# The last layer's eight maps: from every token through every map to 39 gathered blocks

### What is the reference?

```python
def _L1_ffn_ref(x, gate_w, W, atoms, expert_atom_weights, importance, mask_idx):
    TOP_K = 2                                   # of E = 8 experts, H = 512, NS = 4096
    xt = x.reshape(-1, H)
    logits = jnp.clip(xt @ gate_w.T, -50.0, 50.0)
    top_w, top_idx = jax.lax.top_k(logits, TOP_K)
    rw = jax.nn.softmax(top_w, axis=-1)
    deltas = jax.nn.softmax(expert_atom_weights, axis=-1) @ atoms
    weighted = deltas * jax.nn.sigmoid(importance)
    rows, cols = mask_idx // H, mask_idx % H
    vals = jnp.einsum('tk,tks->ts', rw, weighted[top_idx])
    xg = xt[:, cols]
    contrib = jax.ops.segment_sum((xg * vals).T, rows, num_segments=H)
    return (xt @ W.T + contrib.T).reshape(B, S, H)
...
x = x + tanh(g_xattn[0]) * _L0_xattn_ref(_layernorm(x), ...)   # rope on q and k
x = x + tanh(g_ffn[0]) * _L0_ffn_ref(_layernorm(x), ...)       # 16 experts, 4 a token
x = x + tanh(g_xattn[1]) * _L1_xattn_ref(_layernorm(x), ...)
x = x + tanh(g_ffn[1]) * _L1_ffn_ref(_layernorm(x), ...)
```

### Which lines change?

The masked products of all tokens with all eight maps are replaced by `routed_maps`: a token's normed row is written to DRAM; the router gives each token a place in the region of each of its two experts; a plan assigns an expert and a start to each of 39 steps (the most that 4096 entries in blocks of 128 can need; steps without rows work on padding rows). Each step gathers 128 rows, turns them, multiplies them in float32 with its expert's map, scales the rows and adds them to a copy of the residual in DRAM, one step's store after the one before has landed. At the end that copy is moved to the output. The maps are copied on chip from expert-innermost to expert-outermost order, half of the experts by ScalarE and half by VectorE. W is turned and written into the table at the start, where zeros were written. In the rope attention the rotation, and the two parts that follow it, each come one slot earlier.

```diff
 def rope_attention(...)
-    ROTATE_AT = {-12: 0, -11: 1, -8: 2, -7: 3}
-    HIGH_AT = {-11: 0, -10: 1, -7: 2, -6: 3}
-    LOW_AT = {-10: 0, -9: 1, -6: 2, -5: 3}
+    ROTATE_AT = {-13: 0, -12: 1, -9: 2, -8: 3}
+    HIGH_AT = {-12: 0, -11: 1, -8: 2, -7: 3}
+    LOW_AT = {-11: 0, -10: 1, -7: 2, -6: 3}
...
 def scatter_tables(...)       # sync
+            eng.dma_start(Wraw[:, :, :], W.rearrange("(r p) c -> p r c", p=P)).then_inc(w_in, 16)
...
-            for at in range(0, row, 4096):
-                w = min(4096, row - at)
-                eng.dma_start(flat[:, at:at + w], zeros[:, 0:w]).then_inc(zeroed, 16)
+            for k in range(KD):
+                eng.wait_ge(wide_ready, k + 1)
+                eng.dma_start(table[k * P * H:(k + 1) * P * H, :].rearrange("(p r) e -> p (r e)", p=P),
+                              wide[:, k].rearrange("p r e -> p (r e)")).then_inc(zeroed, 16)
...                            # scalar
+            for k in range(KD):
+                eng.wait_ge(w_turned, k + 1)
+                eng.activation(wide[:, k], wb[k % 3][:, :].unsqueeze(2).to_broadcast([P, H, E]), ACT.Copy).then_inc(wide_ready, 1)
...
+def routed_maps(nc, core, gate_w, table, out):
+    E, K = gate_w.shape[0], 2
+    BLOCK = P
+    NR = (T * K + E * (BLOCK - 1)) // BLOCK
...
+    XR, ENT, RING = 4, 6, 4
+    AHEAD = 2
...                            # sync
+            def entries(r):
+                ge(eng, y_sent, 16 * (r - ENT + 1))
+                at = eng.value_load(plan_i[0:1, 1, r:r + 1], min_val=0, max_val=PADS)
+                eng.dma_start(entry[:, r % ENT, :], slots[bass.ds(at, BLOCK), :]).then_inc(entry_in[r % ENT], 16)
...
+            for k in range(KD):
+                eng.dma_start(y_rows[k * 4 * P:(k + 1) * 4 * P, :].rearrange("(t p) d -> p t d", p=P),
+                              core.X[:, 4 * k:4 * k + 4, :]).then_inc(x_kept, 16)
+                for t in range(4 * k, 4 * k + 4):
+                    eng.wait_ge(xn_ready, t + 1)
+                    eng.dma_start(xn_rows[t * P:(t + 1) * P, :], xn[:, t % XR, :]).then_inc(xn_kept[t % XR], 16)
+                if k < 2:
+                    map_rows(k)
+            for k in range(2, KD):
+                eng.wait_ge(m_first, k - 1)
+                eng.wait_ge(m_second, k - 1)
+                map_rows(k)
+            eng.wait_ge(plan_known, 1)
+            eng.wait_ge(ent_sent, 16 * NT * K)
+            for r in range(NR):
+                entries(r)
+            eng.wait_ge(y_sent, 16 * NR)
...
+                eng.dma_start(of[rows, :], y_rows[rows, :]).then_inc(stored, 16)
...                            # gpsimd
+            def gather(r):
+                ge(eng, rows_turned, r - RING + 1)
+                eng.wait_ge(entry_in[r % ENT], 16 * (r // ENT + 1))
+                eng.indirect_dma_start(out=xg[:, r % RING, :], out_offset=None, in_=xn_rows,
...
+            def add_rows(r):
+                eng.wait_ge(y_scaled, r + 1)
+                ge(eng, y_sent, 16 * r)
+                eng.indirect_dma_start(
+                    out=y_rows, out_offset=bass.IndirectOffsetOnAxis(ap=entry[:, r % ENT, 1:2].bitcast(U32), axis=0),
+                    in_=ysb[:, r % RING, :], in_offset=None, compute_op=ALU.add).then_inc(y_sent, 16)
...
+            for r in range(-AHEAD, NR):
+                if r + AHEAD < NR:
+                    gather(r + AHEAD)
+                if r >= 0:
+                    add_rows(r)
...                            # tensor
+            def maps(r):
+                e = eng.value_load(plan_i[0:1, 0, r:r + 1], min_val=0, max_val=E - 1)
+                eng.wait_ge(rows_copied, r + 1)
+                ge(eng, y_scaled, r - 1)
+                for k in range(KD):
+                    m = eng.matmul(Y[r % 2][:, :], xT[:, r % 2, k, :],
+                                   Me[:, bass.ds(e, 1), k, :].rearrange("p o d -> p (o d)"),
+                                   start=(k == 0), stop=(k == KD - 1))
+                m.then_inc(y_done, 1)
...                            # scalar, after the plan is known
+            for k in range(KD):
+                eng.wait_ge(m_in[k], 16)
+                eng.activation(Me[:, 0:E // 2, k, :], M[:, k % 2, :, 0:E // 2].rearrange("p r e -> p e r"),
+                               ACT.Copy).then_inc(m_first, 1)
...                            # vector
+            make_plan()
+            for k in range(KD):
+                eng.wait_ge(m_in[k], 16)
+                eng.tensor_copy(Me[:, E // 2:E, k, :], M[:, k % 2, :, E // 2:E].rearrange("p r e -> p e r")).then_inc(m_second, 1)
+            for r in range(NR):
+                scaled(r)
```

More of the change, by code:

```diff
@@ L791, in _ @@
                     scores(s + LEAD)
[L794 to L909, removed]
@@ L2214, in scatter_tables @@
         sem = semaphores(nc, ctx, "st_")
-        zeros = sb("zeros", [P, 4096])
+        zeros = sb("zeros", [P, NS * E // P])
+        Wraw, wide = sb("Wraw", [P, KD, H]), sb("wide", [P, KD, H, E])
         row_i = sb("row_i", [P, NS], I32)
@@ L2234, in scatter_tables @@
         HALF = C // 2
-        acc = [ctx.enter_context(nc.psum_tensor(f"st_acc{i}", [P, HALF * NP * E], F32)) for i in range(2)]
+        acc = [ctx.enter_context(nc.psum_tensor(f"st_acc{i}", [P, 512], F32)) for i in range(2)]
+        wb = acc + [ctx.enter_context(nc.psum_tensor("st_wb", [P, 512], F32))]
         dups = ctx.enter_context(nc.psum_tensor("st_dups", [P, C], F32))
@@ L2346, in _, with turn_maps @@
         def _(eng):
+            def turn_maps(k):
+                for r in range(KD):
+                    m = eng.transpose(wb[k % 3][:, r * P:(r + 1) * P], Wraw[:, r, k * P:(k + 1) * P], core.ident[:, :])
+                m.then_inc(w_turned, 1)
             eng.wait_ge(vseq, 3)
             eng.transpose(tb[:, :], ea[:, :], core.ident[0:E, 0:E]).then_inc(tb_done, 1)
+            eng.wait_ge(w_in, 16)
+            for k in range(3):
+                turn_maps(k)
             eng.wait_ge(atoms_in, 16)
@@ L2369, in _, with ge, map_rows @@
             m.then_inc(summed, 1)
[L2372 to L2382 removed]
+def routed_maps(nc, core, gate_w, table, out):
+    E, K = gate_w.shape[0], 2
+    BLOCK = P
+    NR = (T * K + E * (BLOCK - 1)) // BLOCK
+    REGION = T
+    PADS = E * REGION
+    GT = 4
+    NG = NT // GT
+    XR, ENT, RING = 4, 6, 4
+    AHEAD = 2
+    CONSTS = 7
+    assert NR <= 64
+    def ge(eng, sem, n):
+        if n > 0:
+            eng.wait_ge(sem, n)
+    xn_rows, y_rows = core.xn_rows, core.y_rows
+    slots = nc.dram_tensor("d_slots", [PADS + BLOCK, 2], F32, kind="Internal").ap()
+    with ExitStack() as ctx:
+        sb = lambda n, shape, dt=F32: ctx.enter_context(nc.sbuf_tensor("d_" + n, shape, dt))
+        sem = semaphores(nc, ctx, "d_")
+        M, Me = sb("M", [P, 2, D, E]), sb("Me", [P, E, KD, D])
+        lnsc, st, lw = sb("lnsc", [P, NT, 2]), sb("st", [P, NT, 6]), sb("lw", [P, 5, NT])
+        xn = sb("xn", [P, XR, D])
+        xT = sb("xT", [P, 2, KD, P])
+        raw, gwT = sb("raw", [E, D]), sb("gwT", [P, KD, E])
+        lg, p, ex, rank = sb("lg", [P, NT, E]), sb("p", [P, GT, E]), sb("ex", [P, GT, E]), sb("rank", [P, GT, E])
+        m1, s1 = sb("m1", [P, GT]), sb("s1", [P, GT])
+        tri = sb("tri", [P, E, E])
+        gt, eq = sb("gt", [P, GT, E, E], BF16), sb("eq", [P, GT, E, E], BF16)
+        mask = sb("mask", [P, NT, E], BF16)
+        earlier, ones = sb("earlier", [P, P], BF16), sb("ones", [P, P], BF16)
+        none = sb("none", [P, GT * E], BF16)
+        empty = sb("empty", [P, BLOCK, 2])
+        region_i, region = sb("region_i", [P, E], I32), sb("region", [P, E])
+        expert_i, expert = sb("expert_i", [P, E], I32), sb("expert", [P, E])
+        at_step_i, at_step = sb("at_step_i", [P, 1], I32), sb("at_step", [P, 1])
+        token = sb("token", [P, NT, K], I32)
+        slot, sel = sb("slot", [P, GT, E]), sb("sel", [P, GT, E])
+        at_k = sb("at_k", [P, GT, K])
+        at_u = sb("at_u", [P, NT, K], U32)
+        ent = sb("ent", [P, NT, K, 2])
+        nb_i, nb, base, end = (sb("nb_i", [P, E], I32), sb("nb", [P, E]), sb("base", [P, E]), sb("end", [P, E]))
+        nb_p, inside, t_e = sb("nb_p", [P, E, E]), sb("inside", [P, 2, E]), sb("t_e", [P, E])
+        plan = sb("plan", [P, 4])
+        plan_i = sb("plan_i", [1, 2, 64], I32)
+        entry = sb("entry", [P, ENT, 2])
+        xg, ysb = sb("xg", [P, RING, D]), sb("ysb", [P, RING, D])
+        XT = [ctx.enter_context(nc.psum_tensor(f"d_XT{i}", [P, KD * P], F32)) for i in range(2)]
+        LG = [ctx.enter_context(nc.psum_tensor(f"d_LG{i}", [P, 512], F32)) for i in range(2)]
+        R = ctx.enter_context(nc.psum_tensor("d_R", [P, 512], F32))
+        Y = [ctx.enter_context(nc.psum_tensor(f"d_Y{i}", [P, D], F32)) for i in range(2)]
+        counts = R[:, 0:GT * E]
+        totals = R[:, GT * E:GT * E + E]
+        gw_in, gw_turned, gw_ready, m_first, m_second = [
+            sem(n) for n in ("gw_in", "gw_turned", "gw_ready", "m_first", "m_second")]
```

(213 more changed lines are left out.)

251 lines of the change are left out of this document (86 added, 165 removed).

### What does the profiler show before the change?

One profiled execution on the slowest core, in us unless ns is written; L12 is line 12 of the kernel. 1 busy time (PEld: TensorE's weight loads), 2 busy tenths in 40 slices (PEclk: granted clock), 3 DMA queues, 4 the chain that ended last, 5 costly groups with the idle time before them and its releaser, 6 DMA issues. The chain is left out here.

```text
span 2566.3 us, 39893 instructions
## 1 busy us (share of the span) xinstructions
PE 2285.2 (89%) x13511; PEld 1738.3 (68%) x13511; DVE 1495.8 (58%) x2745; ACT 1157.3 (45%) x2840; POOL 698.0 (27%) x709
## 2 busy tenths in 40 slices
PE   3789999998598889999999999478999986699999
PEld 1466655655387779999999999245555554588887
DVE  5666666665555535666666665546677666435352
ACT  1477666666332225555555555046656662101010
POOL 2122222211205322444444443164445410000000
PEclk9899999998799899999999999689999998799999
DMA  8000000000211246888988886400000003000001
GB/s 301 12 6 1 6 6 6 6 1 1 81 59 34 46 152 191 239 238 234 246 242 231 237 246 167 154 9 5 5 5 5 1 1 148 0 1 0 0 0 65
DMA packets 138650, 217.43 MB, mean 85 GB/s; under 512 B 31000, under 2 KB 85400, under 8 KB 137238
## 3 DMA queue, kind: packets, MB, share of 16 engines
q1 hardware_dynamic: 110752, 165.56, 19.8%
q0 software_dynamic: 27712, 49.50, 9.8%
HBM read 167.74 MB, written 47.25 MB: 84 GB/s over the span
## 5 line engine op out<-in xcount | busy, mean ns | idle before, releaser
L600 ACT ACTIVATE a_P<-a_SC,a_nm 128x256 f32<-128x256 f32 x512 | 235.8, 475 | 123.8 <-DVE a_nm L515 123.8
L1186 POOL DMA_INDIRECT b_y_rows<-b_ysb,b_entry x94 | 175.7, 1869 | 349.5 <-ACT b_ysb L1329 331.0
L515 DVE TENSOR_REDUCE a_nm<-a_SC 128x2 f32<-128x512 f32 x256 | 164.9, 686 | 180.9 <-PE a_SC L745 180.9
L2545 PE MATMUL d_Y<-d_mh,d_xT 128*128 128x512 f32 x1024 | 254.7, 391 | 12.9 <-DVE d_ml L2497 12.9
L1398 DVE TENSOR_TENSOR b_wl<-b_raw,b_wh 128x1472 fp32r<-128x1472 f32 x147 | 243.3, 1684 | 3.0 <-ACT b_wh L1321 3.0
L2545 PEld LDWEIGHTS d_Y<-d_mh,d_xT 128*128 128x128 f32 x1024 | 193.2, 189 | 53.6 <-issue 13.3
L1321 ACT ACTIVATE b_wh<-b_raw 128x1472 fp32r<-128x1472 f32 x147 | 205.2, 1436 | 1.6 <-DMA b_raw<-in_L_ffn_sd 1.6
L2501 DVE SCALAR_TENSOR_TENSOR X<-d_Y,d_gb,X 128x512 f32<-128x512 f32 x128 | 93.0, 752 | 171.9 <-PE d_Y L2545 171.9
L756 PEld LDWEIGHTS a_T<-ident,a_P 128*128 128x128 f32 x1024 | 121.6, 147 | 67.8 <-issue 40.0
L1410 DVE TENSOR_TENSOR b_al<-b_AT,b_ah 128x384 fp32r<-128x384 f32 x126 | 70.2, 557 | 153.5 <-ACT b_ah L1339 151.4
L756 PE MATMUL a_T<-ident,a_P 128*128 128x128 f32 x1024 | 147.3, 285 | 13.4 <-DVE a_PT L527 11.7
(11 more groups left out here) (402 smaller groups left out, 5310.3 us busy)
## 6 DMA issues: line engine op xcount, KB each, us to landing
b_raw<-in_L_ffn_wg SPq DMA_DIRECT2D x47, 704.0 KB
b_raw<-in_L_ffn_wu SPq DMA_DIRECT2D x47, 704.0 KB
b_raw<-in_L_ffn_wd SPq DMA_DIRECT2D x47, 512.0 KB
b_raw<-in_L_ffn_wd SPq DMA_DIRECT2D x47, 192.0 KB
table<-st_zeros SPq DMA_DIRECT2D x4, 2048.0 KB, 20.9
d_M<-table SPq DMA_DIRECT2D x4, 2048.0 KB
X<-in_x SPq DMA_DIRECT2D x4, 1024.0 KB
b_xn_rows<-b_xg SPq DMA_DIRECT2D x16, 256.0 KB, 2.7
```

The lines of the kernel that those rows point to most:

```text
L515: eng.tensor_reduce(nm[:, g % 4, j, :], SC[j][:, :].rearrange("p (t k) -> p t k", t=BT), AX.X, ALU.max, negate=True).then_inc(topped, 1)
L600: e = eng.activation(Pr[:, i, t, :], SC[j][:, t * S:(t + 1) * S], ACT.Exp, bias=nm[:, g % 4, j, t:t + 1], accum_out=den[:, h, t:t + 1])
L1186: eng.indirect_dma_start(out=y_rows, out_offset=bass.IndirectOffsetOnAxis(ap=entry[:, r % ENT, h, 1:2].bitcast(U32), axis=0), in_=ysb[:, v ...
L2545: m = eng.matmul(Y[t % NBANK][:, :], xT[x_][:, k, t * P:(t + 1) * P], w_[:, k, :], start=(i == 0), stop=(i == 3 * KD - 1))
```

### How fast was the old version?

| | before |
|---|---|
| median of 3 runs | 2568.45 us |
| the profiled execution, its time / its span | 2568.21 / 2566.3 us |
| TensorE products, busy | 2285.2 us (89%) |
| VectorE / ScalarE / GpSimd, busy | 1495.8 / 1157.3 / 698.0 us |
| DMA traffic | 217.43 MB, mean 85 GB/s |
| window 2500 to 2550 us: TensorE / VectorE busy | 50.00 / 14.80 us |

### What did the forecast say?

The prediction took serial store landings in DRAM, no longer TensorE, to pace the last stage. Its terms, -162 + 42 + 18 + 6 = -96 us, gave about 2472 us; it predicted 2470 us, range 2420 to 2525.

### What happened to the run time?

Run time went down by 3.0%.

The changed kernel takes 2489.33 us (median of 8 runs, 2482.52 to 2500.25) against 2566.89 us for the kernel before (8 runs): a ratio of 0.9703, 95% interval 0.9684 to 0.9722. It is 77.6 us faster. The profiled execution took 2482.72 us, with a span of 2481.0 us, 85.3 us less than the span before.

What follows compares the result with a forecast made beforehand.

Steps and rivals of the forecast that it cites:

- TensorE's products with the maps: Last stage before: the chain of waits is TensorE alone, with 14% of the span, some 360 to 370 us.
- the new writing of the table: Kernel start: W and spread maps written instead of zeros; with rope's earlier rotation put at +6 us.
- The saving of the steps: Last stage: 39 blocks at 203 us against about 365 us for the map products, a term of -162 us.
- A step: Last stage: one block with its wake-up, paced by the previous store's landing, about 5.2 us.
- The bounds: Last stage: stores landing in 10.3 us end near 2671 us, in 3.8 us near 2420 us; slower had chance 0.04.
- The products of a block: Last stage: four float32 products of 512 columns at about 0.49 us each; with four transposes near 2.6 us of TensorE.
- The growth up to the first map product: Last stage's preamble: DRAM writes, places and map copies take about 92 us against 50, a term of +42 us.
- The maps' copies: Last stage's preamble: maps reordered only after the plan, in strided copies of about 4.1 us.
- The end: After the last landing: 4 MB copied from DRAM to DRAM, about 24 us against 6, a term of +18 us.
- the front: Ahead of the last stage: table writing at the start and rope's earlier rotation, a term of +6 us.

### Why was the prediction right, and where its sum was not?

The main cause of the result: the kernel is 77.6 us faster by two independent gains. The routed last layer, alone, took 2521.94 us against 2564.46 us (-42.5 us), because 39 blocks of gathered rows replace 128 products of a tile with a map (242.5 us against 351.4 us), which outweighs a longer way to the first product and a longer end. The rotation, alone moved one slot earlier, took 2532.03 us (-32.4 us), because TensorE no longer waits for its PSUM bank: 24.2 us of idle time are gone, and the products of the context take 63.9 us in place of 73.8 us.

- Foreseen, and so: TensorE's products with the maps bounded the last stage before (350.69 us busy of 351.4 us), and no longer do: in the steps TensorE is busy for 178.02 of 242.4 us, and these products have 0% of the chain.
- The rotation was put at a loss together with the new writing of the table, 6 us for both. This step failed: the rotation gained 32.4 us by itself, and the new table writing showed no cost clear of the noise (with the last layer changed alone the last stage began at 2140.1 us, before at 2142.0 us). The rows to see it were in the trace of before: 24.2 us of TensorE's idle time ahead of the token transposes, ended by the rotation's last line. The prediction had worked out the last stage alone.
- The saving of the steps was mis-sized: 162 us were forecast and 108.9 us measured. The products before were put at 365 us and took 351.4 us. A step was put at 5.2 us, the landing of one store before the next is issued; it took 6.21 us, and the 39 steps 242.5 us where 203 us were put. The landing was nearly as long as supposed, 4.9 us, and 5.69 us from store to store once it alone set the pace (gathers three steps ahead instead of two, 2465.42 us). But what set the pace of most steps was a loop that the prediction did not name: a gather is issued behind a store, lands 4.2 us later, and its transposes stand in TensorE's order ahead of the previous block's products, which the store two steps on needs. So 28 of the 39 stores waited last for the scaled rows (105.2 us) and 11 for the landing (33.1 us). Such a loop took 13.5 us in the first 14 intervals, where the stores came in pairs, and 11.7 us in an even stretch later, for two steps each. Without the landing wait, the lead still two steps, the kernel took 2516.51 us, so taking the wait away did not shorten the steps; with both changed it took 2411.78 us (in these two the odd blocks' rows go to a second array and are left out of the sum).
- The bounds were worked out from rows that were not the stores'. The landing was put between 3.8 and 10.3 us, for an end between 2420 and 2671 us. The stores with addition in `expert_ffn`, from which the price was taken, landed in 4.7 to 6.5 us; the 10.3 us were a write of zeros, the 3.8 us a load. By the same sum, 39 landings of 4.7 to 6.5 us end at 2452 to 2523 us.
- The products of a block were priced at 4 x 0.49 us. A float32 product stands in the trace as two records (312 for 156 products), so a product takes twice that: 3.60 us for four at a granted clock of 1.00, 0.90 us each, and 1.0 us on the mean of the steps. An estimate from these rows: with 2.0 us in place of 3.7 us the loop of 11.66 us would take about 10 us, 5 us a step, less than the 5.69 us of the landings, and would not have set the pace; no run shows this. Before, 1536 fp32r products of the same size took 351.4 us, 0.229 us each, at a granted clock of 0.99. The Trainium skill, page "FP8 and Floating Point Precision", section "TensorE Precision Notes", says that true FP32 takes four passes through the array; by that rule the trace agrees, with 0.90 to 0.229 us, a factor of 3.9.
- The growth up to the first map product was forecast at 42 us (from 50 to 92 us) and measured at 44.0 us (from 67.6 to 111.6 us), but by another path, and with both figures put some 18 to 20 us too low: that the difference fits is luck. The maps' copies were taken for its end; they were done at 2213.8 us, ahead of the first gathered rows at 2216.9 us. In the trace the chain ran through the tokens' transposes and router products (2119.8 to 2172 us, at a granted clock of 0.50), then 16 stores of entries issued one after the other, mostly 1.26 us apart, from 2172.7 to 2195.1 us, and a last landing of 12.98 us, while two map loads were under way. This is read from one trace and was not tested by an experiment.
- The end, the move of the residual's copy from DRAM to the output, was forecast at +18 us and took +15.3 us.

Summed over the profiled spans: -108.9 + 44.0 + 15.3 - 35.7 = -85.3 us, against a forecast of -162 + 42 + 18 + 6 = -96 us. The forecast time was close in good part by luck: the front came out 41.7 us better than its term, and made up for most of the 53.1 us that the steps did not bring. The last layer alone, at 2521.94 us, would have come 50 us above the forecast 2472 us.

### What carries over to other kernels?

In a pipeline of gather, product and store, follow one loop through all the engines' program orders, and divide its time by the number of steps that it spans: raising the lead from two to three steps was worth 24 us here; taking away the wait for a store's landing cost 27 us at a lead of two steps and gained 54 us at three. The chain of waits can run through a piece that was over before the wait was, here the landing: read beside it what ended the idle time of the instruction that waits. A slot moved in another stage can be worth nearly as much as the new stage, here 32.4 us beside 42.5 us: look for the wait that its line ends before putting a price on it. And take a price from rows of the instruction alone: a view of a tile mixes all transfers of it, and one product can stand as two records.

### What did the hardware show that was not expected?

- In the stretch from 2120 to 2172 us TensorE is busy for 41.54 of 52 us, with transposes and float32 products of 8 columns, and the granted clock stays at 0.50, the lower of its two levels, 1.2 GHz; it had been idle for 13.6 of the 14 us before. With float32 products of 512 columns it is 1.00 in the steps of the fastest variant (gathers three steps ahead, no wait for the landing), where TensorE is busy for 149.74 of 156 us. What makes the difference, no run here shows.
- An indirect store that adds 128 rows of 2 KB lands 4.9 us after its issue (4.5 to 6.2), and the gather of as many rows 4.2 us (3.7 to 4.9), with hardly any other traffic. The Trainium skill, page "DMA: Bandwidth & Descriptors", section "Anatomy of one DMA — SWDGE (gpsimd) path", gives a fit of 2.0 us and the bytes over 436e3 for a DMA from GpSimd, by which 256 KB would take an estimated 2.6 us. These row-wise transfers took longer, the addition most; the measurement decides.
